# Attention mixing and two-expert FFN: projections ahead of the first kept rows, and GpSimd's scatters ahead of the product h

## The diff under test

TensorE: two groups of ten warming matmuls go; the projections and similarities of all batches come ahead of `mix_kept(0)`; `mix_x` of the next batches moves ahead (batch 1 into the head, batches 2 and 3 into places where the queue waits for a copy of x); `mix_kept` comes right behind `up` of its half unit, for batch 3 one half unit earlier; `count_before` moves to the end of its half unit, behind `down`. ScalarE: another order of copies, splits and moments in the head, two pieces of w_down split before segment 0 in place of four, and the load of gate_w issued later. VectorE: one round of ranking ahead of batch 2's statistics in place of two. GpSimd: scales of x ahead of splits in the head, and in each segment the two scatters of the next batch's rows ahead of the product h of the same half unit.

```diff
--- before.py
+++ after.py
@@ -50,7 +50,8 @@
     NUX = 4
     NOWHERE = 4 * TOK
 
-    WARM = (13, 10, 10)
+    WARM = 13
+    MIXED_AT = (0, 1, 0)
     assert B == 4 and R == 2 and KD == 2 and E == 2 and G == 2 and UNITS == 9
 
     x_tiles = x.rearrange("(t p) d -> p t d", p=P)
@@ -190,7 +191,7 @@
 
         def mixed_at(b):
 
-            return G * SEGMENTS[b][0] + (1 if b else 0) if b < B - 1 else None
+            return G * SEGMENTS[b][0] + MIXED_AT[b] if b < B - 1 else None
 
         def placed_at(b):
 
@@ -394,65 +395,70 @@
 
             schedule = Schedule(pe)
 
-            def segment(b):
+            def experts(b):
+                _, picks = schedule.segment(b)
+                return dict(zip(SEGMENTS[b], (e for _, e in picks)))
+
+            def segment(b, expert):
                 units = SEGMENTS[b]
-                _, picks = schedule.segment(b)
-                expert = dict(zip(units, (e for _, e in picks)))
+                upcoming = None
                 first, end = G * units[0], G * (units[-1] + 1)
                 if not drawn_early(b):
                     transpose_x(units[0])
+                    if b == 1:
+                        mix_x(2)
                     if not late(units[0]) and not whole(units[0]):
                         subtract_x(units[0])
-                if b < B - 1:
-                    mix_x(b + 1)
                 for n in range(first, end + 2):
                     if n < end:
                         up(n, expert[n // G])
+                    if n == mixed_at(b):
+                        mix_kept(b + 1)
                     ahead = n // G + 1 if n % G == G - 1 and n // G + 1 in units else None
                     if ahead is not None:
                         transpose_x(ahead)
                     if first <= n - 1 < end:
                         transpose_h(n - 1)
-                    if n == placed_at(b):
-                        count_before(b + 1)
                     if n == end and drawn_early(b + 1):
                         transpose_x(units[-1] + 1)
                     if first <= n - 2:
                         down(n - 2, expert[(n - 2) // G])
+                    if n == end and b < B - 1:
+                        upcoming = experts(b + 1)
                     if n == end and drawn_early(b + 1) and not late(units[-1] + 1):
+                        mix_x(b + 2)
                         subtract_x(units[-1] + 1)
                     if ahead is not None and not late(ahead) and not whole(ahead):
                         subtract_x(ahead)
-                    if n == mixed_at(b):
-                        mix_kept(b + 1)
+                    if n == placed_at(b):
+                        count_before(b + 1)
+                return upcoming
 
             pe.wait_ge(zeros_ready, 1)
-            keep_warm(WARM[0])
+            keep_warm(WARM)
             project(0)
             similarities(0)
             project(1)
-            similarities(1)
             pe.wait_ge(const_ready, 1)
             mix_x(0)
-            project(2)
-            keep_warm(WARM[1])
+            similarities(1)
+            for t in range(2, B):
+                project(t)
+                similarities(t)
             mix_kept(0)
-            similarities(2)
-            project(3)
             count_before(0)
-            keep_warm(WARM[2])
-            similarities(3)
+            mix_x(1)
             for i in range(PIECES):
                 pe.wait_ge(w_in[i], 32)
             pe.wait_ge(sim_copied, R * B)
+            expert = experts(0)
             for b in range(B):
-                segment(b)
+                expert = segment(b, expert)
 
         @block.scalar
         def _(act):
             act.dma_start(wqk_sb[:, :, :], wqk_t).then_inc(wqk_in, 16)
             act.dma_start(gamma_in[:, :], gamma_raw.partition_broadcast(P)).then_inc(gamma_landed, 16)
-            act.dma_start(gate_sb[:, :, :], gate_w.partition_broadcast(P)).then_inc(gate_in, 16)
             act.preload_act_table(ACT.Silu)
             act.wait_ge(gamma_landed, 16)
             nc.scalar.activation(gamma_th[:, :], gamma_in[:, :], ACT.Tanh, scale=0.5).then_inc(gamma_ready, 1)
@@ -614,8 +620,8 @@
                     weigh(units[0])
                 if b == 0:
                     moments_of_x(3)
-                    split_down(4)
-                    split_down(5)
+                    split_down(2)
+                    split_down(3)
                 for n in range(first, end + 2):
                     if n < end:
                         silu_of(n)
@@ -642,38 +648,39 @@
                     if n < end and n % G == 1 and late(n // G):
                         residual(n // G)
                     if b == 0 and n == 1:
-                        split_down(6)
-                        split_down(7)
+                        for i in range(4, PIECES):
+                            split_down(i)
                     if b < B - 2 and n == placed_at(b) + 1:
                         mix_ln1(b + 2)
                         sigmoid2(b + 2)
 
             copy_projections(0)
-            split_gate_up(0)
+            act.dma_start(gate_sb[:, :, :], gate_w.partition_broadcast(P)).then_inc(gate_in, 16)
             copy_sim(0)
             sigmoid2(0)
+            split_gate_up(0)
+            mix_ln1(0)
+            copy_projections(1)
             split_gate_up(1)
-            mix_ln1(0)
-            centre_gate()
-            copy_projections(1)
-            split_gate_up(2)
             copy_sim(1)
             copy_projections(2)
+            split_gate_up(2)
+            copy_sim(2)
+            copy_projections(3)
+            centre_gate()
             split_gate_up(3)
+            moments_of_x(1)
+            copy_sim(3)
             split_gate_up(4)
-            moments_of_x(1)
-            copy_sim(2)
+            mix_ln1(1)
+            split_gate_up(5)
             centre(0)
-            copy_projections(3)
             sigmoid2(1)
-            copy_sim(3)
-            split_gate_up(5)
             split_gate_up(6)
             split_gate_up(7)
             moments_of_x(2)
-            mix_ln1(1)
-            for i in range(4):
-                split_down(i)
+            split_down(0)
+            split_down(1)
             for b in range(B):
                 segment(b)
 
@@ -837,7 +844,7 @@
                 rank(0, n)
 
 
-            ahead = (1, 2, 2, 0)
+            ahead = (1, 1, 2, 0)
             for t in range(B):
                 last = t == B - 1
                 keep_top(t)
@@ -950,20 +957,19 @@
             pool.wait_ge(const_ready, 2)
             nc.gpsimd.tensor_scalar(minus_ident[:, :], ident[:, :], -1.0, None, ALU.mult).then_inc(const_ready, 1)
 
+            scale_of_x(0)
             split_gate_up(0)
-            scale_of_x(0)
             pool.wait_ge(gate_in, 16)
             nc.gpsimd.tensor_tensor(gate_sb[:, 0, :], gate_sb[:, 0, :], gate_sb[:, 1, :], ALU.subtract).then_inc(gate_apart, 1)
             split_gate_up(1)
             split_gate_up(2)
 
             pool.wait_ge(kept_ready, 1)
-            split_gate_up(3)
+            scale_of_x(1)
             rstd_of_x1(0)
             sort_rows(0)
-            scale_of_x(1)
-            split_gate_up(4)
-            split_gate_up(5)
+            for i in range(3, 6):
+                split_gate_up(i)
             scale_of_x(2)
             pool.wait_ge(kept_ready, 2)
             split_gate_up(6)
@@ -974,10 +980,11 @@
                 for n in range(first, end + 2):
                     if n == placed_at(b):
                         rstd_of_x1(b + 1)
+                    if n == placed_at(b):
+                        sort_rows(b + 1)
                     if n < end and not late(n // G):
                         h_of(n)
                     if n == placed_at(b):
-                        sort_rows(b + 1)
                         if b == 0:
                             split_gate_up(7)
                             scale_of_x(3)
```

## The computation

```python
# block 1, per batch of 256 rows
Q, K = ctx @ Wq.T, ctx @ Wk.T                      # 4 heads of 16
sim = einsum('bhnd,bhmd->bnm', Q, K) / (4 * 4)     # 256 x 256
keep = sim >= (76th largest of its row)
A = sigmoid(sim) * keep
A = (A + A.T) * 0.5
x = x + (1 - g) * layernorm(x) + g * A             # g = sigmoid(gamma_raw)
# block 2, on all 1024 rows, E = 2 experts, FF = 1024
z = layernorm(x)
sel = argmax(softmax(z @ gate_w.T)); w = its probability
y = w * ((silu(z @ w_gate[sel].T) * (z @ w_up[sel].T)) @ w_down[sel].T)
x = x + y
```

## Where the time went without the edit

| | |
|---|---|
| median of 3 runs | 158.94 us (158.75 to 160.62) |
| the profiled execution | 158.53 us, span 156.8 us, mean granted clock 0.898 |
| TensorE busy | 126.2 us, 80% of the span |
| VectorE, ScalarE, GpSimd busy | 97.2, 82.1, 69.4 us |
| TensorE in 34 to 42 us | 2.58 of 8 us busy, ScalarE 8.00 of 8 |
| TensorE in 52.4 to 60.9 us | 4.58 of 8.5 us busy, granted clock 1.00 |
| TensorE in 60.9 to 109 us | 43.81 of 48.1 us busy |
| TensorE's wait for `ux` of the last segment | 0.99 us, to 109.08 us |
| granted clock in 39.4 to 42.3, 42.3 to 48, 48 to 52.4 us | 0.50, 0.64, 1.00 |

### One profiled run, no edit

How to read it: one execution, slowest core, us unless ns; L and a number is a source line. 1 busy time by engine, 2 the same in 40 slices (tenths; PEclk the granted TensorE clock), 3 DMA queues, 4 the chain that set the end, 5 groups by cost and what they waited for, 6 DMA issues and landing times.

```text
span 156.8 us, 2433 instructions
## 1 busy us (share of the span) xinstructions
PE 126.2 (80%) x609; PEld 95.5 (61%) x609; DVE 97.2 (62%) x340; ACT 82.1 (52%) x180; POOL 69.4 (44%) x101
## 2 busy tenths in 40 slices
PE   7713299860899593999988899997999999999980
PEld 4401256540535372878866687885787888888870
DVE  0599991799998799938999301895114343153420
ACT  3136818799992873567358246634317354261410
POOL 6009863558976698353843333576140002010022
PEclk9965555796559999999999999999999999999998
DMA  3699996012000012000031010023201001000000
GB/s 81 216 301 373 401 399 246 0 36 68 0 4 2 2 68 68 33 0 4 34 91 45 0 38 0 2 70 102 71 36 34 0 0 38 0 0 32 4 2 33
DMA packets 6157, 11.50 MB, mean 73 GB/s; under 512 B 959, under 2 KB 3391, under 8 KB 6144
## 3 DMA queue, kind: packets, MB, share of 16 engines
q1 hardware_dynamic: 4960, 8.94, 17.3%
q0 software_dynamic: 816, 2.12, 3.8%
q10 hardware_dynamic: 368, 0.30, 0.5%
HBM read 9.10 MB, written 2.38 MB: 73 GB/s over the span
## 4 chain that ended last, share of the span: by engine, by line
PE 60%; ACT 12%; DMA 11%; POOL 6%; issue 4%; DVE 3%; SPq 1%; POOLq 1%; DVEq 0%; ACTq 0%
PE gu_ps L359 26%; PE y_ps L390 7%; PE gu_ps L351 6%; PE y_ps L383 6%; DMA d_raw<-w_down_dram 5%; DMA sorted_rows<-rows,dest 3%; PE mix_ps L309 3%; DMA ux<-sorted_rows 3%; PE ht_ps L369 3%; PE mix_ps L301 3%; ACT gu_hi L530 2%; PE y_ps L263 2%; PE gu_ps L289 2%; ACT rows L508 2%; POOL gu_lo L873 2%
## 5 line engine op out<-in xcount | busy, mean ns | idle before, releaser
L712 DVE MAX8 top<-left 128x8 f32<-128x256 f32 x72 | 26.5, 404 | 0.0
L565 ACT ACTIVATE silu<-gu_ps,ux 128x512 f32<-128x512 f32 x18 | 12.4, 688 | 26.4 <-PE gu_ps L359 24.4
L930 POOL DMA_INDIRECT out_dram<-o,ux x9 | 9.1, 1006 | 38.3 <-DVE o L814 34.2
L873 POOL TENSOR_TENSOR gu_lo<-gu_raw,gu_hi 128x512 fp32r<-128x512 f32 x16 | 20.0, 1271 | 13.4 <-ACT gu_hi L530 12.6
L722 DVE MATCH_REPLACE8 left<-top,left 128x256 f32<-128x256 f32 x64 | 25.4, 400 | 0.0
L359 PE MATMUL gu_ps<-gu_hi,xt_hi 128*128 x64 | 21.2, 412 | 0.3 <-DVE h L797 0.2
L797 DVE SCALAR_TENSOR_TENSOR h<-gu_ps,w2r,silu 128x512 f32<-128x512 f32 x8 | 6.0, 751 | 23.6 <-PE gu_ps L359 23.6
L359 PE MATMUL gu_ps<-gu_lo,xt_hi 128*128 x64 | 20.1, 395 | 0.0
L359 PE MATMUL gu_ps<-gu_hi,xt_lo 128*128 x64 | 20.1, 395 | 0.0
L383 PE MATMUL y_ps<-d_raw,ht_f 128*128 x80 | 18.8, 383 | 0.0
L917 POOL TENSOR_TENSOR h<-h,silu 128x512 f32<-128x512 f32 x10 | 12.8, 1284 | 13.2 <-ACT h L577 11.8
(11 more groups left out here) (121 smaller groups left out, 247.5 us busy)
## 6 DMA issues: line engine op xcount, KB each, us to landing
gu_raw<-w_gate_up_dram SPq DMA_DIRECT2D x8, 512.0 KB, 10.7
d_raw<-w_down_dram SPq DMA_DIRECT2D x8, 256.0 KB, 11.1
ux<-sorted_rows SPq DMA_DIRECT2D x9, 130.0 KB, 2.1
rows<-x_dram SPq DMA_DIRECT2D x1, 768.0 KB, 10.1
rows<-x_dram SPq DMA_DIRECT2D x1, 256.0 KB, 4.1
h<-gate_w_dram ACTq DMA_DIRECT2D x1, 256.0 KB, 6.3
ctx_sb<-ctx_t_dram SPq DMA_DIRECT2D x1, 192.0 KB, 8.1
out_dram<-o,ux POOLq DMA_INDIRECT x9, 2.4
```

The source lines that it names most:

```text
L565: nc.scalar.activation(silu[:, n % 2, :], gu_ps[2 * (n % 2)][:, :], ACT.Silu, scale=ux[:, n // G % NUX, RSTD:RSTD + 1]).then_inc(silu_read ...
L712: ins = nc.vector.max(top8[:, n % 2, r, :], of)
L873: ins = nc.gpsimd.tensor_tensor(gu_lo[:, at:at + half], gu_raw[:, at:at + half], gu_hi[:, at:at + half].bitcast(F32), ALU.subtract)
L930: nc.gpsimd.indirect_dma_start(out=out[:, :], out_offset=bass.IndirectOffsetOnAxis(ap=ux[:, u % NUX, ID:ID + 1].bitcast(U32), axis=0), in_ ...
```

## Timing with the edit

Slower: a run takes 5.3% more time than it did.

The changed kernel takes 167.81 us (median of 4, 167.49 to 170.08) against 158.84 us of the kernel before in the same session: a ratio of 1.053, with a 95% interval of 1.044 to 1.062. It is 9 us slower; 160.2 us had been forecast. The ratio compares means and leaves out the execution of 170.08 us, which ran in a slower state of the chip.

What follows compares the result with a forecast made beforehand. Bound in the head by ScalarE's queue and the path scatter, reload, transpose, later by TensorE; 158.9 - 1.2 + 0.9 + 0.3 + 1.3 = 160.2 us, range 157.0 to 162.9.

Steps and rivals of the forecast that it cites:

- The first up projection: Head: start near 40.0 instead of 42.35 us, half of the gain lost because the product begins at low clock; -1.2 us.
- the way to slower: Head: first scatter no earlier, ScalarE centring rows behind more splits, while the stalls stand; 162.8 us, slower given 0.20.
- For the first segment: Scatters ahead of h: they gain some 0.6 us, h comes about 3.3 us later; +0.9 us.
- For the second segment: Later count, h near 81.1 us: stall of 2.2, about 1.9 given back by filled waits and earlier mixing; +0.3 us.
- For the third: h behind two scatters of 1.4 us: stall of 2.8, less 1.0 of reload wait and 0.5 of smaller ones; +1.3 us.
- What the rest of the change gives back: Gains inside the terms: 1.2 in the head, 1.9 in the second segment, 1.0 and 0.5 of waits in the third.

## Review

### Why the prediction was wrong

The prediction gave 160.2 us, no difference by 2%; the kernel took 167.8.

**The main cause.** The third segment takes 31.84 us where it took 23.84, 8.0 of the 9 us. In it the first scatter of the last batch takes 5.03 us, because VectorE's eight differences for the low part of w_down run from 98.80 to 103.69 us and the scatter does not get done before them; it ends at 104.68. The product h of the same half unit now stands behind it, so TensorE waits 5.78 us for h, and the clock it is granted then falls to the 1.2 GHz level: four transposes take 1.11 us in place of 0.44, eight down matmuls 3.33 in place of 1.73. With the differences held back until the scatters had landed the scatter took 1.11 us, TensorE waited 1.84 us and the segment took 25.87 us. With h put back ahead of the scatters in that segment alone the kernel took 159.6 us, with h ahead in all three segments 155.8 us. The first segment adds 2.9 us, about 2.5 of them by the same order of scatters and h, without any hold-up of a scatter.

**What is needed for it.** Two parts of the change together. In the kernel before with only the scatters ahead of h, the same overlap was harmless (scatter 1.14 us, kernel 161.5 us). When TensorE's count was then also moved behind the down projection, so that VectorE had to wait 1.76 us for it, the scatter took 5.03 us and the kernel 169.7 us. In the changed kernel VectorE waits 1.07 us. The wait does it only where the scatter stands first: with h ahead of the scatters VectorE waited 1.06 us just the same, and they took 1.15 and 1.35 us. Why a wait of VectorE decides this is not settled. One view, not shown, is that the instructions behind it are all ready when it ends; that they follow each other without a gap is not enough, as with the count written ahead of the destinations the differences did so too and the scatter took 1.36 us. A lead of VectorE, the idleness of GpSimd (1.23 us was shut out, 1.43 and 1.82 were not) and the half unit were each tried as the reason and each failed.

The Trainium skill, "SBUF — State Buffer", section "Who interferes with whom", says that a VectorE instruction with two SBUF inputs contends with a GpSimd instruction that reads SBUF, and that issue order decides who blocks. The trace agrees in kind: each difference reads two SBUF tensors, the scatter reads its rows and indices from SBUF, and each side was seen held up by the other (beside an h of GpSimd that had begun 0.27 us earlier, VectorE's difference took 1.76 us in place of 0.67). It differs in extent: the page speaks of a lock for one instruction, and here the hold-up lasted over eight differences of 0.67 us each. It also differs in that differences under way held up nothing in two runs with scatters first (scatters of 1.14 and 1.36 us). So the port is a likely reason, and no run here shows it.

**Step by step.**

- The first up projection was forecast 2.3 us earlier, half of it lost to the low clock, -1.2 us. It came 1.0 us earlier (41.36), and took 6.33 us in place of 5.68, which leaves -0.35. The rows of batch 0 are centred later by ScalarE, behind more splits (to 33.09 us), so that the first scatter starts at 34.01 us, 1.0 later than before. The prediction had named that as the way to slower; it happened, and the time came from ScalarE being free sooner. It gave 162.8 us for that case, which its terms do not add up to: without the -1.2 they give 161.4.
- For the first segment, scatters ahead of h were forecast to cost 0.9 us. The scatters and h came as forecast in length (1.09, 0.97 and 1.28 us), and so did the waits: 4.73 us for h and none for the reload, where they had been 1.68 and 2.26, is 0.8 more. The term missed the clock, and the segment grew by 2.9 us between landmarks: behind the 4.73 us the transposes and sixteen down matmuls take 5.60 us (1.11 + 4.49) where they had taken about 4.1. Another 0.65 of the 2.9 us are the slower first product. With h ahead of the scatters everywhere the segment took 19.05 us against 21.50: the order alone costs about 2.5.
- For the second segment +0.3 us was forecast, from a stall of 2.2 and 1.9 given back. The stall was 1.9 and the segment 0.6 us shorter. This step held in kind; the segment came out 0.9 us better than forecast.
- For the third, +1.3 us was forecast: a stall of 2.8 behind two scatters of 1.4, less 1.5 of waits that go. This is the step that failed, and it measured +8.0 us: the first scatter took 5.03 us in place of 1.4, the stall was 5.78 us, 2.3 us of half clock followed, and the wait for the reload (0.99 us) went but 1.07 us of register reads between the last two down projections took its place. The scatter's 1.4 us had been read where h ran ahead of it (1.37 us, from 102.27); it was taken as a property of the instruction and was one of the neighbourhood. With the differences out of the way the two scatters took 1.11 and 0.97 us and the stall 1.84.
- What the rest of the change gives back was put at 4.6 us in the sum (1.2, 1.9 and 1.5). With h ahead of the scatters everywhere the changed kernel is 2.2% faster than the kernel before, about 3.5 us: right in sign, somewhat too large.

### What to carry to other kernels

A duration read in a row holds for the neighbours that the row had. Before an instruction of GpSimd is moved, look at what VectorE runs from the moment it is released, above all a row of two-input operations, and whether VectorE comes out of a wait there. And an instruction that feeds TensorE should not stand behind a DMA issue for work that is needed a segment later: here 1 to 5 us of scatter came ahead of 1.3 us of h, and each idle stretch of TensorE near 5 us was paid a second time at the lower clock.

### What the runs showed of the hardware that had not been expected

- The same indirect scatter from GpSimd, beside the same eight VectorE differences, took 1.14, 1.15, 1.36, 1.37, 5.03 or 5.36 us, by the order of work around it; shut out, it ended 0.99 to 1.00 us behind the last difference.
- A scatter released by a wait starts 0.8 us after the release (destinations finished at 98.82, start at 99.65), one that follows h in the kernel before starts 0.17 us behind it; the order of two instructions thus also moves this start in or out of the path.
- After 4.73 us of idleness in the first segment and after 5.78 us in the third TensorE began at the lower clock, while after its wait of 1.85 us in the second the eight down matmuls took 1.73 us, at full clock. A short wait is no guarantee: in two variants of the changed kernel (with the differences 0.4 us later, and with the third pair one half unit later), profiled in executions of 171.1 and 169.4 us, the same wait of 1.84 to 1.85 us was followed by 3.41 and 3.40 us for these matmuls, at a mean granted clock of 0.52 and 0.51.
